# One-hots for the relation sums: absolute value and Relu on ScalarE in place of a comparison on VectorE

## What was changed

VectorE no longer makes one-hots. For each column ScalarE computes the absolute value of destination minus index, one instruction of 128x128, and then for the whole batch one Relu of 1 minus that value, 128x512, which gives 1 where they are equal and 0 elsewhere. The differences have a buffer of two batches. The first three batches are made behind the second key copy, and the others, three batches ahead of use as before, between ScalarE's other work at the places below.

```diff
--- before.py
+++ after.py
@@ -737,6 +737,8 @@
         sb, ps, sem = tensors(nc, ctx)
         rows = sb("rows", [P, RING, BATCH, D])
         oh = sb("oh", [P, RING, BATCH, P])
+        away = sb("away0", [P, 2, BATCH, P])
+        one = sb("one0", [P, 1])
         kx = sb("kx", [P, 3, 2, 2, FL])
         kf = sb("kf", [P, 3, 2, 2, FQ])
         kvT = sb("kvT", [P, FQ + FL])
@@ -783,6 +785,7 @@
         y_turned = sem("y_turned")
         y_used = sem("y_used")
         oh_ready = sem("oh_ready")
+        away_ready = sem("away_ready0")
         agg_done = sem("agg_done")
         agg_added = sem("agg_added")
         gathered = [sem(f"gathered{r}") for r in range(RING)]
@@ -831,6 +834,7 @@
             nrm_k = st.nrm[:, H * T:].rearrange("p (h t) -> p h t", h=H)
 
             scale = float(DH) ** 0.25
+            link.inc(dve.memset(one[:, :], 1.0))
             link(dve.memset(w_f[:, :], 1.0 / N))
             link.inc(dve.memset(w_f[P - DH:, CH - 2:CH - 1], 0.5 / N))
             link(dve.memset(w_f[0:DH, CH - 1:], scale ** 2 / N))
@@ -855,11 +859,6 @@
             link(dve.memset(sel[3 * DH:, CH, 0:DH], 1.0))
             dve.sem_inc(consts, 1)
 
-            def one_hot(s):
-                dve.tensor_tensor(oh[:, s % RING], st.iota[:, :].unsqueeze(1).broadcast_to([P, BATCH, P]),
-                                  st.dloc[:, s * BATCH:(s + 1) * BATCH].unsqueeze(2).broadcast_to([P, BATCH, P]),
-                                  ALU.is_equal).then_inc(oh_ready, 1)
-
             def tiles_of(s):
                 if not s:
                     return None
@@ -876,8 +875,6 @@
                 if s:
                     for g in range(GR):
                         add_sum(GR * (s - 1) + g, tiles[g])
-                if s + 3 < NBATCH:
-                    one_hot(s + 3)
 
             def keys(n):
                 p, m = n // HG, n % HG
@@ -953,8 +950,6 @@
                                   ALU.mult).then_inc(y_used, 1)
 
             query(0)
-            for s in range(3):
-                one_hot(s)
             query_rest(0)
             query_low(0)
             for p in range(PAIRS):
@@ -999,6 +994,18 @@
 
         @block.scalar
         def _(act):
+            def one_hot(s):
+                if s >= NBATCH:
+                    return
+                for j in range(BATCH):
+                    at = s * BATCH + j
+                    last = nc.scalar.activation(away[:, s % 2, j], st.iota[:, :], ACT.Abs, bias=st.dloc[:, at:at + 1], scale=-1.0)
+                last.then_inc(away_ready, 1)
+                if s >= RING:
+                    act.wait_ge(agg_done, GR * (s - RING + 1))
+                act.wait_ge(away_ready, s + 1)
+                nc.scalar.activation(oh[:, s % RING], away[:, s % 2], ACT.Relu, bias=one[:, 0:1], scale=-1.0).then_inc(oh_ready, 1)
+
             def spread_keys(n):
                 act.wait_ge(kn_ready, n + 1)
                 if n >= HG and n % HG < 2:
@@ -1051,6 +1058,11 @@
             for p in range(PAIRS):
                 for m in range(HG):
                     spread_keys(HG * p + m)
+                    if not p and m == 1:
+                        for s in range(3):
+                            one_hot(s)
+                    if m in AT_KV[p]:
+                        one_hot(kv_batch(p, m) + 3)
                 take_kv(p)
                 for g in range(BL):
                     q = BL * p + g
@@ -1058,11 +1070,17 @@
                     take_a(q, 1)
                     if g:
                         take_y(q - 1)
+                    one_hot(y_batch(p, g, 0) + 3)
                     if q + 1 < NB20:
                         high(q + 1)
                         middle(q + 1)
+                    one_hot(y_batch(p, g, 2) + 3)
+                    if q + 1 < NB20:
                         take_q(q + 1)
+                    one_hot(y_batch(p, g, 4) + 3)
                 take_y(BL * p + BL - 1)
+                if p + 1 < PAIRS:
+                    one_hot(kv_batch(p + 1, SEAM) + 3)
 
         @block.tensor
         def _(pe):
```

## The computation

```python
# relation gather: one row per edge, summed by destination
W = jnp.einsum('rb,bio->rio', comp, basis)
H = jnp.einsum('ni,rio->nro', x, W)
msg = H[src, etypes]
agg = jax.ops.segment_sum(msg, dst, num_segments=N_NODES)
...
# token mixing, per head: products of pairs of normalised keys and of queries
kv_mod = jnp.einsum('bhni,bhnj,bhne->bhije', kn, kn, vN)
kv = jnp.einsum('bhnd,bhne->bhde', kn, vN)
y = A * jnp.einsum('bhni,bhnj,bhije->bhne', qn, qn, kv_mod) + scale ** 2 * Bc * jnp.einsum('bhnd,bhde->bhne', qn, kv) + scale ** 4 * Cc * vsum
```

## Where the time went without the edit

| | |
|---|---|
| time, median of 3 (lowest to highest) | 2338.96 us (2335.95 to 2339.63) |
| profiled execution | 2335.13 us, span 2333.4 us |
| PE busy | 2063.6 us (88%) |
| DVE busy | 1364.7 us (58%) |
| ACT busy | 734.1 us (31%) |
| POOL busy | 1110.6 us (48%) |
| DVE making one-hots (line 859) | 93 of 0.684 us, between 326 and 835 us |
| stretch 470 to 503 us (keys of one pair) | PE 30.70, DVE 28.74, ACT 3.80, POOL 25.08 us busy of 33.00 |
| stretch 503 to 588 us (queries of that pair) | PE 76.69, DVE 60.77, ACT 17.30, POOL 59.81 us busy of 85.00 |

### Profiler output for the unedited kernel

The page is one execution under the profiler, slowest core; times in us unless marked ns, Lnnn a source line. Parts: engine busy times, 40 slices in busy tenths (PEclk is TensorE's granted clock), DMA queues, the critical chain, the costliest instruction groups (busy, mean ns, idle before and its releaser), DMA issues. The chain is left out here.

```text
span 2333.4 us, 31472 instructions
## 1 busy us (share of the span) xinstructions
PE 2063.6 (88%) x9471; PEld 1300.2 (56%) x9471; DVE 1364.7 (58%) x2817; ACT 734.1 (31%) x1960; POOL 1110.6 (48%) x1109
## 2 busy tenths in 40 slices
PE   8999959899898986899959688888887989999999
PEld 3455524444444455666636466666675855565565
DVE  7686547777878665333344488888887842112121
ACT  4322211211111221233312455555553333323322
POOL 5788867776676600355520377777774410000000
PEclk9999979999999995799979799999999999999999
DMA  4133333333333427233331488888886300000000
GB/s 131 43 116 112 118 99 103 102 103 95 91 97 91 92 20 255 39 57 60 52 99 51 147 245 241 239 239 241 239 240 134 111 1 0 10 10 0 10 9 8
DMA packets 123653, 242.14 MB, mean 104 GB/s; under 512 B 27767, under 2 KB 77950, under 8 KB 120798
## 3 DMA queue, kind: packets, MB, share of 16 engines
q0 software_dynamic: 61120, 160.41, 26.7%
q1 hardware_dynamic: 62366, 79.71, 10.5%
HBM read 196.43 MB, written 43.45 MB: 103 GB/s over the span
## 5 line engine op out<-in xcount | busy, mean ns | idle before, releaser
L2012 POOL DMA_INDIRECT rows_g<-g_table,row_src x372 | 352.9, 949 | 235.7 <-POOLq L97 122.7
L2258 PE MATMUL p_ag<-rows_g,oh_g 128*128 128x260 f32 x1488 | 399.6, 408 | 73.7 <-issue 51.3
L822 POOL DMA_INDIRECT rows<-h_table,row_rel x372 | 360.7, 970 | 152.4 <-issue 100.1
L2258 PEld LDWEIGHTS p_ag<-rows_g,oh_g 128*128 128x128 f32 x1488 | 257.4, 192 | 103.7 <-issue 78.0
L2624 DVE SCALAR_TENSOR_TENSOR x<-p_yf,cw_f,x 128x256 f32<-128x256 f32 (+1 forms) x160 | 66.4, 477 | 278.6 <-PE p_yf L2784 278.6
L1077 PE MATMUL p_agg<-rows,oh 128*128 128x256 f32 x744 | 195.2, 396 | 25.1 <-DVE x L873 25.0
L2120 DVE TENSOR_TENSOR rows_g<-rows_g,p_e 128x2048 f32<-128x2048 f32 x93 | 211.7, 2276 | 0.0
L348 POOL DMA_INDIRECT slot_table<-rec_f,idx x140 | 177.4, 1267 | 41.7 <-issue 41.7
L1077 PEld LDWEIGHTS p_agg<-rows,oh 128*128 128x128 f32 x744 | 131.6, 190 | 89.0 <-DVE x L873 42.3
L942 DVE TENSOR_TENSOR fT<-a_sb,p_sel 128x512 f32<-128x512 f32 x200 | 128.5, 683 | 74.8 <-ACT a_sb L1038 43.1
L2784 PE MATMUL p_yf<-f,h_f 128*128 128x256 f32 (+1 forms) x640 | 145.7, 381 | 0.8 <-ACT h_f L2676 0.8
(11 more groups left out here) (468 smaller groups left out, 3504.4 us busy)
## 6 DMA issues: line engine op xcount, KB each, us to landing
h_table<-h_out SPq DMA_DIRECT2D x20, 1024.0 KB, 4.4
where_g<-d_table SPq DMA_DIRECT2D x93, 128.0 KB, 4.1
w<-in_L_ffn_W SPq DMA_DIRECT2D x16, 512.0 KB, 8.9
rows<-h_table,row_rel POOLq DMA_INDIRECT x372
rows_g<-g_table,row_src POOLq DMA_INDIRECT x372
g_table<-row SPq DMA_DIRECT2D x20, 260.0 KB, 2.0
f<-in_L_ffn_W SPq DMA_DIRECT2D x16, 256.0 KB, 6.5
xT_table<-xT SPq DMA_DIRECT2D x20, 128.0 KB, 1.7
```

Of the source, the lines that this page charges most:

```text
L822: pool.indirect_dma_start(rows[:, r, j], None, st.h_rows, bass.IndirectOffsetOnAxis(ap=st.row_rel[:, at:at + 1], axis=0)).then_inc(gathere ...
L2012: pool.indirect_dma_start(rows[:, r, j], None, st.g_table, bass.IndirectOffsetOnAxis(ap=st.row_src[:, at:at + 1], axis=0)).then_inc(gather ...
L2258: last = pe.matmul(p_a[:, k % NS, h, 0:HALF], oh[:, r, j], rows[:, r, j, h * HALF:(h + 1) * HALF], start=j % SUP == 0, stop=j % SUP == SUP ...
```

## A guess before measuring

The prediction took VectorE to bound the key parts and TensorE's wait for the additions the query part. Savings of 11.6 and about 1 us, less 2 us, gave 10.6 us net: 2328.5 us, range 2321 to 2337.

## Timing with the edit

The edit hardly moved the run time (-0.34%).

| | before | changed |
|---|---|---|
| time, median | 2337.34 us (9 runs) | 2330.44 us (9 runs) |
| ratio, 95% interval | | 0.9966 [0.9956, 0.9976] |
| span of the profiled execution | 2333.4 us | 2328.8 us |
| DVE busy | 1364.7 us | 1308.9 us |
| ACT busy | 734.1 us | 909.3 us |

The kernel is 6.9 us faster by the medians; the interval of the ratio allows 5.6 to 10.3 us. The range of 2321 to 2337 us holds it. One-hots of 63.5 us (93 of 0.684 us) left VectorE, and about a ninth of that came back as time. The changed kernel's lines are numbered otherwise: the additions are line 872, the key products 884 and 896, the selection copy 1045.

A forecast was written before the change was run, and what follows sets the result against it.

The forecast's parts named there:

- VectorE bounds the key parts and a one-hot there costs time: Key parts: VectorE sets the pace and the one-hot stands directly in the cycle, 0.68 us per batch.
- Nothing is saved in the query part: Query part: additions hold TensorE (0.69 us of waiting); removing the 0.68 us only lengthens the feature product's 0.20 us wait.
- The sum per key block: Key part: 0.34 us saved per batch if tile-number reads move up, nearly the whole 0.68 us where no read follows.
- The term forecast at 11.6 us in all: Key parts: per pair about four batches at 0.34, two or three at about 0.6, so 2.9 us, times four.
- Opening: Stage's start: three one-hots give about 1 us; four ScalarE one-hots, about 9.5 us, before the third key copy cost 2 us.
- ScalarE has room: ScalarE: 2.3 us added per batch, no table load visible, fits beside key copies into a period of about 4.1 us.
- the 10.6 us of the sum: Whole stage: net saving, from 11.6 us in key parts, about 1 us gained and 2 us charged at the opening.

## Afterwards

### Why the prediction was right in direction and its sum was not

The main cause of the 6.9 us: in the key parts VectorE sets the pace, and the one-hot of 0.68 us stood in its chain, but in 17 of the 27 places where it stood there, two reads of tile numbers ran in the same time. At the other ten places its removal gave 0.60 us each, at these 17 between 0.02 and 0.05 us. With the reads moved behind the block's longest product in both kernels, the removal gave 0.60 us at both kinds of place, and the same change is worth 11.2 us by the medians (2331.21 to 2320.03 us), whose scatter is some 5 us. By the traces it shortens the three key parts between pairs of heads by 7.9 us in place of 6.1 us.

- **VectorE bounds the key parts and a one-hot there costs time: right.** A key stretch, from the last selection copy of one pair of heads to the first of the next, holds a key part and one query block. The three of them became 1.8 to 2.2 us shorter each (60.99, 61.30 and 60.93 us before). With only the query part's one-hots moved they kept their old length (60.95, 61.19, 60.94 us) and the kernel took 2335.33 us against 2337.85, a ratio of 0.9993 [0.9983, 1.0003].

- **Nothing is saved in the query part: right.** A query block takes 16.88 us before and after; the feature product's wait for TensorE rose from 0.20 to 0.80 us, which is the relief given away again.

- **The sum per key block: this step failed.** The prediction took the idle 0.29 us ahead of the next key product for the reads, rightly, but had them start with the one-hot, and so move up by 0.34 us when it went. They did not. From the second addition to the next key product it was 1.31 us with the one-hot and 1.26 to 1.29 us without (340.25 to 341.51 us), so such a block gained 0.02 to 0.05 us. The reads had run beside the one-hot all along, and its going only laid them bare, as 0.86 us of idle. Blocks without a read gained 0.60 us, as forecast. A pair of heads after the first has three places of that kind and four with reads: 3 x 0.60 and 4 x 0.05 make 2.0 us at most, against 2.9 us forecast and 1.8 to 2.2 us measured. The first pair, forecast at 2.9 us too, has only one place without reads and five with, and gained about 0.7 us. The term forecast at 11.6 us in all was about 6.8 us.

- **Opening: the loss was put too high.** For the start of the stage, 1 us of gain and 2 us of loss were forecast, the loss because ScalarE makes the one-hots of four batches ahead of the third key copy. They took 7.7 us and not about 9.5, as four absolute values in a row take 1.28 us together and not four times 0.387. They did hold VectorE for 1.60 us, and its third large product came 0.50 us late by the stage's own time. But VectorE had waited there for TensorE's first sums before (1.16 us), and the fourth key product came 1.0 us early. How much of this 1.0 us is the change's stays open: TensorE's granted clock rose from 0.50 to 1.00 at 17.2 us into the stage and not at 19.5. In the kernel with only the query part's one-hots on ScalarE, where VectorE makes all of the opening's, it rose at 17.6 us, and the fourth key product came 23.25 us into the stage, against 23.18 in the changed kernel and 24.19 in the one before. So a forecast loss of 1 us stands against a gain of 0.1 to 1.0 us, which made up for 1 to 2 of the 4.8 us that the term above was too high. That the sum came near the measured time is in part this luck.

- **ScalarE has room: right.** The 2.3 us a batch, which were 1.9 us, fit. With one-hots made for the first six batches only, which leaves the later sums wrong, the key stretches were 59.12, 59.25 and 58.80 us against 59.21, 59.10 and 58.78 us with all of them on ScalarE. No idle stands ahead of the 372 absolute values, though copies and Identity run between them. The Trainium skill, "ScalarE: Activation LUTs", section "Table sets: the hidden batching unit", states that cheap functions such as Relu, copy, Identity and absolute value are in every set; by that rule, no table load falls due here, and the trace agrees.

So the opening and the key stretches save 7.8 us and not the 10.6 us of the sum, and 0.9 us of it may be the clock's in the opening. The medians differ by 6.9 us. From the stage's first VectorE instruction to its last selection copy the two profiled executions differ by 6.1 us, because the granted clock fell in one query block of each, at different cost: the block that is otherwise 17.0 to 17.3 us took 20.37 us in the changed kernel and 18.52 us in the one before.

### What to carry to other kernels

Before pricing the removal of a short instruction, ask what runs in its shadow. Register reads of an engine's sequencer leave no record; they show only as idle with no releaser ahead of the next instruction, and the idle that was visible with the one-hot in place (0.29 us) is just what the instructions ahead did not cover of about 1.26 us. Measure from the last instruction that stays to the next one that stays, at places with and without the read, and put the reads behind the longest instruction of the block: moved so, they left the changed kernel at 2320.03 us, 10.4 us faster, which is more than the change itself gave.

### What the runs showed of the hardware

Reading two tile numbers into VectorE's registers takes 1.26 to 1.29 us, counted from the start of the instruction ahead to the start of the next one, while instructions already queued go on: a one-hot of 0.68 us ran beside the reads for 0.05 us at most, and with the reads moved behind it a product of 2.28 us did so at no visible cost. The Trainium skill, "Advanced Engine Details and Errata", section "Sequencer Loop", has engine instructions pushed into a queue and control instructions executed by the sequencer itself, which agrees with this. The Trainium skill, "DMA: Bandwidth & Descriptors", section "Latency and other measured facts", gives about 600 ns as the floor of a `tensor_load`. If each of these reads is such a load, which no run here shows, an estimate by that page is 1.2 us for two, and the trace's 1.26 us is near it.

After the opening, the granted clock falls to its lower level for some 3 to 7 us in places. From there to the last selection copy, it does so in all six traces only at the seams between key and query parts, where TensorE stands idle for 1.7 to 2.7 us, and not at each of them: at four seams in the kernel before and at two in the changed one. In a query part this costs time. Windows of the changed kernel (busy us and instructions of PE, PEld, DVE, ACT, POOL, then PEclk, DMA share, GB/s):

```profile
373.00:390.00 17.00, 14.78 (x54) 6.45 (x54) 10.32 (x22) 7.77 (x19) 13.04 (x14) 0.80 0.36 107
```

At 0.80, which mixes the levels of 1.2 and 2.4 GHz, the block was 3.3 us longer, half of the whole measured gain. In a key part that VectorE paces it costs next to nothing: the changed kernel's first key stretch, with such a fall, took 59.21 us, and that of the kernel with one-hots for six batches only, without one, 59.12 us. So a single trace's span doesn't measure a change of this size. Equal parts of the stage do, where the clock was the same in both or, as here, is seen not to matter; in the opening it did matter, by 0.9 us.
